# A convolution pair: the second one's loads sent eleven chunks ahead instead of seven

### What does this kernel compute?

```python
def reference(x, ...):
    x = x + _L0_conv_ref(_gn(x), L0_conv_w_experts, L0_conv_bias, L0_conv_fc_w, L0_conv_fc_b)
    x = x + _L1_conv_ref(_gn(x), L1_conv_weight_int8, L1_conv_scale_weight, L1_conv_bias)
    return x

def _L1_conv_ref(x, weight_int8, scale_weight, bias):
    n = 127
    scale_input = max(abs(x)) / 128
    x_q = round(clip(x / scale_input, -n, n))
    acc = conv(x_q, weight_int8)          # 3x3, zero padding
    return acc * (scale_input * scale_weight) + bias
```

### What was edited?

`AHEAD1` goes from 7 to 11, and the loads count on eight semaphores in turn (`RING1`) instead of four. The issuing loop of SyncE is written out over the 16 chunks of an image, and ScalarE's loop has a body of eight chunks instead of four. The stores and their four semaphores stay, and so does the wait for the store three chunks back ahead of each load.

```diff
--- before.py
+++ after.py
@@ -28,7 +28,9 @@
 QMAX = 127.0
 ROUND = 1.5 * 2 ** 23
 AHEAD = 4
-AHEAD1 = 7
+AHEAD1 = 11
+
+RING1 = 8
 EPS = 1e-5
 TAPS = 6 * T
 TAPS1 = 3 * G * P + 6 * T
@@ -203,7 +205,7 @@
         load_turn = sem("load_turn")
         stats_turn = sem("stats_turn")
         quant_ready = sem("quant_ready")
-        mid_in = sems("mid_in", RING)
+        mid_in = sems("mid_in", RING1)
         out_sent = sems("out_sent", RING)
         scaled_done = sem("scaled_done")
         clipped_done = sem("clipped_done")
@@ -309,26 +311,19 @@
                 for e in range(2):
                     sp.wait_ge(mid_out[e], SENT[e] * (N // 2 + 1))
 
-                def step1(b, j, u, loads):
-                    n = b * KC + j * RING + u
+                def step1(b, u, loads):
+                    n = b * KC + u
                     sp.wait_ge(out_done, 2 * n + (2 + AHEAD))
-                    sp.dma_start(out[b, j * RING + u], xs[:, j * RING + u, 0:CW]).then_inc(out_sent[u], 16)
+                    sp.dma_start(out[b, u], xs[:, u, 0:CW]).then_inc(out_sent[u % RING], 16)
                     if loads:
 
-                        place = (u + 1) % RING
-                        sp.wait_ge(out_sent[place], 16 * (b * (KC // RING) + j + (u + 1) // RING))
-                        k = j * RING + u + AHEAD1
-                        sp.dma_start(xs[:, k % KC if isinstance(k, int) else k, 0:CW],
-                                     mid_chunks[b * KC + j * RING + (u + AHEAD1)]).then_inc(mid_in[(u + AHEAD1) % RING], 16)
+                        sp.wait_ge(out_sent[(u + 1) % RING], 16 * (b * (KC // RING) + (u + 1) // RING))
+                        sp.dma_start(xs[:, (u + AHEAD1) % KC, 0:CW],
+                                     mid_chunks[b * KC + (u + AHEAD1)]).then_inc(mid_in[(u + AHEAD1) % RING1], 16)
 
                 def image1(b, first_image, last_image):
-                    with sp.Fori(0, KC // RING - 2) as j:
-                        for u in range(RING):
-                            step1(b, j, u, not first_image)
-                    for j in range(KC // RING - 2, KC // RING):
-                        for u in range(RING):
-                            own = j * RING + u + AHEAD1 < KC
-                            step1(b, j, u, not first_image if own else not last_image)
+                    for u in range(KC):
+                        step1(b, u, not first_image if u + AHEAD1 < KC else not last_image)
 
                 image1(0, True, False)
                 with sp.Fori(1, B - 1) as b:
@@ -492,23 +487,23 @@
                 act.wait_ge(quant_ready, 1)
 
                 def scaled(b, j, u, first_image):
-                    n = b * KC + j * RING + u
+                    n = b * KC + j * RING1 + u
                     if not first_image:
-                        act.wait_ge(mid_in[u], 16 * (b * (KC // RING) + j + (1 - KC // RING)))
+                        act.wait_ge(mid_in[u], 16 * (b * (KC // RING1) + j + (1 - KC // RING1)))
 
                     act.wait_ge(q16_done, n + (AHEAD - 1))
-                    nc.scalar.activation(y[:, u % 2, :], xs[:, j * RING + u, 0:CW], ACT.Identity,
+                    nc.scalar.activation(y[:, u % 2, :], xs[:, j * RING1 + u, 0:CW], ACT.Identity,
                                          scale=q_scale[:, bass.ds(b, 1)], bias=q_bias[:, bass.ds(b, 1)]).then_inc(scaled_done, 1)
 
                 for e in range(2):
                     act.wait_ge(mid_out[e], SENT[e] * (N // 2 + 1))
                 act.wait_ge(first_in, 16 * KC)
-                with act.Fori(0, KC // RING) as j:
-                    for u in range(RING):
+                with act.Fori(0, KC // RING1) as j:
+                    for u in range(RING1):
                         scaled(0, j, u, True)
                 with act.Fori(1, B) as b:
-                    with act.Fori(0, KC // RING) as j:
-                        for u in range(RING):
+                    with act.Fori(0, KC // RING1) as j:
+                        for u in range(RING1):
                             scaled(b, j, u, False)
 
             @block.tensor
```

### Where does the old version spend its time?

The page is one execution under the profiler, slowest core; times in us unless marked ns, Lnnn a source line. Parts: engine busy times, 40 slices in busy tenths (PEclk is TensorE's granted clock), DMA queues, the critical chain, the costliest instruction groups (busy, mean ns, idle before and its releaser), DMA issues.

```text
span 3245.1 us, 111618 instructions
## 1 busy us (share of the span) xinstructions
PE 2762.8 (85%) x46278; PEld 1101.6 (34%) x46406; DVE 2623.1 (81%) x2855; ACT 1580.8 (49%) x1057; POOL 1189.9 (37%) x854
## 2 busy tenths in 40 slices
PE   1998998899889989988999688888888878888887
PEld 0333333333333333333333233332322222232222
DVE  7777777777877777778775399998888888888888
ACT  0555665556555656655565544443333333333332
POOL 2766666667666666766666300000000000000000
PEclk9999999999999999999999899999999999999999
DMA  7988998999889889988998759999999999999998
GB/s 284 311 292 291 314 316 292 304 315 303 296 301 328 293 289 313 318 293 300 313 316 267 251 241 418 426 419 377 382 384 379 380 382 384 380 381 387 380 384 330
DMA packets 194153, 1079.70 MB, mean 333 GB/s; under 512 B 29280, under 2 KB 29280, under 8 KB 95744
## 3 DMA queue, kind: packets, MB, share of 16 engines
q1 hardware_dynamic: 194048, 1078.73, 91.4%
HBM read 541.74 MB, written 536.87 MB: 332 GB/s over the span
## 4 chain that ended last, share of the span: by engine, by line
PE 41%; DMA 23%; DVE 18%; issue 11%; ACT 4%; SPq 2%; DVEq 1%; POOL 1%; ACTq 0%; POOLq 0%
PE acc L552 19%; DMA xs<-mid 18%; PE acc L534 14%; DMA xs<-in_x 6%; PE acc L657 5%; DVE xs L918 4%; DVE bn L700 4%; DVE y L903 3%; ACT y L500 3%; DVE maxs L792 2%; PE acc L672 2%; PE acc L662 1%; DVE ballots L749 1%; ACT y L464 1%; SPq L265 1%
## 5 line engine op out<-in xcount | busy, mean ns | idle before, releaser
L552 PE MATMUL acc<-stage,w 32*32 32x512 f32 x23808 | 906.0, 622 | 76.0 <-PE acc L552 46.1
L388 POOL TENSOR_TENSOR stage<-xs,cst 128x2056 f32<-128x2056 f32 x256 | 920.3, 3613 | 111.3 <-PE acc L552 108.9
L500 ACT ACTIVATE y<-xs,q_bias,q_scale 128x2048 f32 x256 | 536.1, 2094 | 843.3 <-DMA xs<-mid 725.8
L657 PE MATMUL acc<-stage,w 128*128 128x512 bf16 x2944 | 733.2, 400 | 181.0 <-DVE xs L918 169.0
L792 DVE TENSOR_REDUCE maxs<-squared 128x2048 f32 (+1 forms) x256 | 583.5, 2279 | 351.3 <-ACT squared L469 347.2
L464 ACT ACTIVATE y<-acc,y_bias 128x2048 f32<-128x2048 f32 x256 | 503.5, 1967 | 503.8 <-PE acc L552 319.1
L534 PE MATMUL acc<-stage,w 64*32 64x512 f32 x12288 | 700.0, 594 | 14.8 <-POOL stage L388 11.5
L918 DVE SCALAR_TENSOR_TENSOR xs<-acc,out_scale,xs 128x1024 f32 (+1 forms) x512 | 642.2, 1279 | 67.1 <-PE acc L672 65.1
L700 DVE BATCH_NORM_STATS2 bn<-xs 128x6 f32<-128x512 f32 x1024 | 622.9, 678 | 69.2 <-DMA xs<-in_x 49.4
L469 ACT ACTIVATE squared<-y,minus_mean 128x2048 f32<-128x2048 f32 x256 | 512.7, 2003 | 231.6 <-DVE maxs L792 212.5
L552 PEld LDWEIGHTS acc<-stage,w 32*32 32x32 f32 x23808 | 399.4, 105 | 542.6 <-issue 476.6
(11 more groups left out here) (99 smaller groups left out, 577.8 us busy)
## 6 DMA issues: line engine op xcount, KB each, us to landing
xs<-in_x SPq DMA_DIRECT2D x256, 1028.0 KB, 9.6
xs<-mid SPq DMA_DIRECT2D x256, 1024.0 KB, 14.3
out<-xs SPq DMA_DIRECT2D x256, 1024.0 KB, 12.4
mid<-y SPq DMA_DIRECT2D x256, 512.0 KB, 5.7
mid<-y SPq DMA_DIRECT2D x256, 256.0 KB
mid<-y SPq DMA_DIRECT2D x512, 128.0 KB
edges<-in_ends SPq DMA_DIRECT2D x16, 128.5 KB, 9.0
squared<-in_w_int SPq DMA_DIRECT2D x1, 864.0 KB, 4.6
```

Of the source, the lines that this page charges most:

```text
L388: copied = nc.gpsimd.tensor_tensor(stage[:, c % PLACES, :], xs[:, slot_of(c, odd), :], one.to_broadcast([P, G * WP]), ALU.mult)
L500: nc.scalar.activation(y[:, u % 2, :], xs[:, j * RING + u, 0:CW], ACT.Identity, scale=q_scale[:, bass.ds(b, 1)], bias=q_bias[:, bass.ds(b, ...
L552: made = nc.tensor.matmul(acc[quadrant(2 - 2 * (q // 2) + (h ^ t % 2)), at:at + W], w32[quadrant(r), (3 + dx) * T:(4 + dx) * T], rows[:, d ...
L657: nc.tensor.matmul(acc[:, at(a)], w8[:, tap:tap + P], far(a)[:, dx:dx + W], start=(dx == 0), stop=(dx == 2))
```

### How long did it take before?

| what | value |
|---|---|
| time, median of 3 runs | 3241.85 us (3239.77 to 3244.72) |
| the profiled execution's own time | 3246.87 us |
| its span | 3245.1 us |
| PE busy | 2762.8 us (85%) |
| DVE busy | 2623.1 us (81%) |
| ACT busy | 1580.8 us (49%) |
| POOL busy | 1189.9 us (37%), none in the second convolution |
| chain that ended last, by engine | PE 41%, DMA 23%, DVE 18%, issue 11%, ACT 4% |
| of it, DMA xs<-mid | 18% |
| HBM over the span | 332 GB/s |

### What was predicted before the run?

The prediction took the DMA queue and VectorE as both near their limit in the second convolution, with late loads ending the good stretch. About two thirds of a possible 110 us, 77 us, gave 3165 us, range 3125 to 3240.

### Faster or slower?

Run time went down by 1.3%.

| | before | eleven ahead | ratio, 95% interval |
|---|---|---|---|
| first comparison | 3243.28 us (3239.77 to 3250.64, 4 runs) | 3202.13 us (3192.11 to 3221.80, 4 runs) | 0.9873 (0.9848 to 0.9899) |
| the same two again, in a later session | 3246.19 us (3241.08 to 3258.08, 18 runs) | 3229.63 us (3193.65 to 3240.70, 9 runs) | 0.9937 (0.9904 to 0.9970) |

The kernel is faster, by 41 us in the first comparison and 17 us in the second. The kernel before repeats within some 20 us; the changed one spreads over nearly 50 us. The profiled execution of the changed kernel took 3221.80 us (span 3220.0 us), so it is the slowest of its four.

The account below looks back on a forecast made before the run.

Parts of the forecast that it names:

- late loads end the good stretch: Second convolution: loads landing in 14.4 instead of 9.6 us end the 4.92 us steps; eleven ahead gives about 40 us, not 20.
- the queue and VectorE are both near their limit: Second convolution, 2060 to 2100 us: VectorE busy 39.16 of 40 us, queue at 426 GB/s, 4.92 us a chunk.
- the earlier first loads: Start of the second convolution: first loads at output 5 instead of 9, at 285 GB/s, worth about 10 us of transfers.
- the wait for the store three back would bind only sometimes: Before each load: caps the queue at about three stores and three loads; stores land in 12.5 us, under 15 us.
- about two thirds of 110 us: Second convolution: 201 steps at 4.92 us would save 0.55 us each, about 110 us; about 77 us of that expected.
- the term: Second convolution: the expected saving from the longer good stretch, about 77 us, giving 3165 us.
- The way to slower: Second convolution: more loads delay stores, whose wait blocks the issuing engine; another per cent lost, 3255 us; slower given 0.12.
- The other main case: Second convolution: queue can't hold 426 GB/s with engines out of step; only earlier start won, near 3230 us; no separate chance.

### Why was the prediction right or wrong?

**What the time came from.** The main cause of the gain is that loads eleven ahead keep ScalarE supplied longer, while one sixteenth of every transfer falls behind. That late part takes about 5.05 us a step against steps of 4.92, so the last landing of a store creeps from under 8 us upwards by about 0.12 us a step. With seven ahead the loads come too late when they take 14.4 us, some 55 steps in, and the step goes from 4.92 to 5.5 us. With eleven ahead the steps of 4.92 us last for 112. In the two profiled executions that was worth 32.7 us, and 25.1 us of it were left at the end. With only the number 11 put back to 7 in the changed kernel it took 3245.58 us against 3246.55 before, so all of the gain is the depth.

**What it went to.** The main cause that the gain stayed at 41 us (17 us when measured again) is the wait left in front of each load, for the store three chunks back. It held the issuing queue 161 times, 637.3 us in all, where it had not held it once. With that wait moved to the store five back, the same kernel took 3149.11 us, 97 us under before; seven ahead with the wait five back took 3240.69 us. So the wait limits mainly the deeper kernel (the looser wait was worth 6 us at seven ahead), and it is what turned a possible 97 us into 17 to 41.

The points of the prediction:

- That late loads end the good stretch, and that depth lengthens it: right. The landing times of 9.6 and 14.4 us and ScalarE's 614.4 us of waits pointed to it, and the depth put back alone confirmed it. With eleven ahead something else ends it: where the rate starts to fall, 2420 to 2440 us, ScalarE waits for no load, and the issuing queue waits 12.8 of 20 us for stores.
- That the queue and VectorE are both near their limit at 4.92 us: not borne out for VectorE. A VectorE instruction of 178 ns added to each step left the step at 4.92 us and the kernel before at 3246.32 us. A busy share of 98% was no proof that the engine sets the pace. What does is open, since the steps took 4.92 us also where the queue moved only 285 GB/s.
- That the earlier first loads win about 10 us: wrong. The queue moved 385 GB/s there instead of 285, and the steps were 4.92 us either way. At the end little is won either: VectorE put out the last 15 chunks in 72.1 us instead of 76.6, and then the late part took 5.9 us longer to land.
- That the wait for the store three back would bind only sometimes, stores landing in 12.5 us against 15 us of three steps: this is the step that failed and cost most. It took a landing time that the shallow loads themselves had held down as if it would stay. Once loads no longer stopped the creep, stores went past 14.8 us near 2300 us and to 20.5 us (median of 2100 to 3200 us), and from 2430 us on the wait bound at nearly every step.
- That about two thirds of 110 us would be won, 3165 us: the term was sized at 77 us, and 41 us was measured, or 17 us the second time. In the profiled pair the longer good stretch was worth 32.7 us, and the slow stretch behind it was no faster than before (4.2 us slower over 128 steps). The measured 3202.13 and 3229.63 us are inside the range of 3125 to 3240 because the range was 115 us wide; the sum itself missed by 37 and 65 us.
- The way to slower, that more loads in flight delay the stores and their wait blocks the issuing engine: this mechanism is the one that came, though it was given 0.12. Stores landed in 20.5 us instead of 12.5. It didn't make the kernel slower, since it set in only after the longer good stretch; the slow stretch was 0.6% slower than before, counted by VectorE's outputs.
- The other main case, that the queue can't hold 426 GB/s once its engines are out of step: not so in that form. With the wait five back the late part landed 27.4 us after the issue, and the queue still moved 416 GB/s.

**What the drop is.** Shown: the drop goes with long packets. In the good stretch 2 or 3 in a thousand take over 400 ns and the others 309; in the slow one it is 80 to 110 in a thousand. With the wait five back, where loads and stores went out mostly one at a time at the end, it was 21 in a thousand and the rate held. Argued, not shown: that pairs of a load and a store issued more than 5 us apart let the 15 prompt parts run dry, that these start again together and get in each other's way, and that this also delays the late part (its load then takes 3.2 to 4.7 us instead of 2.45 in every second or third step) and so keeps the pairs apart. For it, the packets in flight fell from never under 15 to as few as 4 (kernel before) and 9 (eleven ahead) in the slow stretch. Against its being the whole story, the long packets came first at the onset: 12 of 142 from 2417 to 2420 us in the changed kernel, with 15 or more in flight, and the first dip after 2426 us. And the changed kernel had stretches such as 2640 to 2690 us with pairs 5.0 to 5.1 us apart, few long packets (1 to 3%) and never under 15 in flight. So what starts the drop is open.

Open too is why one sixteenth of a store takes 2.6 us and not 2.5. The Trainium skill, "DMA: Bandwidth & Descriptors", section "Latency and other measured facts", says that two of the 16 DMA engines are usually slower in traces, and offers as an unsure guess a cause that belongs to DMAs issued from GpSimd. Here one part falls steadily behind (a second comes 2.2 us after the rest in the slow stretch of the kernel before, and not in the good one), and on a queue that the page of the profile lists as hardware_dynamic with 194048 packets, issued by SyncE. So here the measurement decides, and the cause is open.

### What carries over to other kernels?

When a landing time creeps up while the rate is full, look at the 16 parts of the transfers before blaming the whole queue: a single part that is 3% too slow sets every wait on a complete transfer. Before a prefetch is deepened, list every other wait that the same queue passes, and check it against the landing time that the deeper prefetch will allow, not the one that the shallow one has; the wait on a place to become free should reach as far back as the places do. And a DMA share near 1 does not mean full rate: read it beside the GB/s.

### What was not expected of the hardware?

- Once loads ran beside the stores, one of the 16 parts of each store landed late, up to 18 us behind the next (26.8 us against 6.9 to 9.6 us for store 200 with the wait five back), while the other 15 stayed together.
- The same queue with the same bytes ran at 426 GB/s with packets of 309 ns, or at 354 to 369 GB/s over 100 us with a tenth of the packets at over 400 ns, at a DMA share near 1 in both.
- With some ten transfers not landed, an issue took 2.0 us in the median and up to 6.0 us instead of 0.35 us, and the steps lengthened only to 5.03 us, where with the semaphore wait three stores back they went to 5.1 to 6.0 us.
- A VectorE instruction of 178 ns in each step cost nothing at seven ahead (ratio 1.0003), and went with about 21 us more at eleven ahead (3251.09 against 3229.63 us, of two sessions on two chips).
